# A ring of eight slots whose tiles the low parts overwrite, splits of 2048 columns, and side jobs moved behind other splits

## Chip, cores and metric

The kernel runs on one core of a Trainium2 chip. The metric is the device time of one execution in microseconds (us); lower is better.

## What is computed

The input x is (2, 64, 64, 32). It is normalised in groups and goes through two blocks, each added to its input. The first block is a spectral attention over patches of 8 x 8 pixels; it holds nearly all of the work, since its four weights have 2048 x 16384 elements each (537 MB in all, float32):

```python
xn = _ln(x, ln1_scale, ln1_bias)
q = _proj_heads(xn, Wq, bq)          # 8x8 patch convolutions to 8 heads of 32
k = _proj_heads(xn, Wk, bk)
v = _proj_heads(xn, Wv, bv)
out = irfft2(rfft2(_x_to_patch(q)) * rfft2(_x_to_patch(k)))
out = _ln(_patch_to_x(out), ln2_scale, ln2_bias)   # over the 32 channels
o = v * out
y = _patch_conv(o, Wo, bo)           # back to 32 channels
return y + x
```

The second block takes the 16 x 16 lowest modes of a transform of the 64 x 64 image through a complex matrix, adds a pointwise convolution and applies gelu.

## The kernel before

All tokens (128 patches) lie on the partitions. The weights are streamed once. A weight tile is 128 x 8192 floats; it comes in four loads of 128 x 2048 floats (1 MB), called pieces here. Q and K have one tile each for every channel d of 32, then V and O one tile each. The order of tiles is Q(0), K(0), Q(1), K(1) ... K(31), V(0), V(1), O(0), V(2), O(1) ... V(31), O(30), O(31). The first 64 tiles are the Q/K stage, the others the V/O stage.

TensorE multiplies in a reduced 32-bit format (f32r), so every weight is split: ScalarE copies it into `w_hi` with rounding (line 356), VectorE writes the remainder into `w_lo` (line 641), and TensorE makes three matmuls of 512 columns for each of 16 blocks of a tile (lines 897 to 899): high by high, low by high, high by low. The unit of splitting is a sub of 1024 columns, eight to a tile, two to a piece; `blocks` does the six matmuls of one sub.

What is kept in the on-chip memory and which wait lets it be reused:

- `ring`, four slots of 2048 floats for the raw weights. SP issues all loads; before a load into a slot it waits until `lo_done` says that VectorE has split what was there (line 286).
- `w_hi` and `w_lo`, eight entries of 1024 each in `arena`. ScalarE's copy waits for the load (`arrived`, one semaphore for each slot) and, by `mm_done`, for the matmuls of the sub eight before (line 355). VectorE waits for `hi_done`, TensorE for `lo_done` at every sub.

The sequence on each engine is written out by hand, and every engine works in that order. Beside the splits there are side jobs, put behind certain splits:

- Q/K stage, for each d: ScalarE takes the result of a tile out of its bank (`row_q`, `row_k`), TensorE turns it (`turn`), VectorE adds the bias (`q_col`, `k_col`), TensorE makes the spectrum (`q_spectrum`, `k_spectrum`), ScalarE copies the spectrum of Q (`q_spectrum` on ScalarE, three parts), VectorE multiplies the spectra (`product_re`, `product_im`), TensorE goes back (`back`), VectorE and ScalarE add up sums and squares (`centre`, `add_y`, `squares`, `add_sq`). The jobs for d run during the tiles of d and d + 1. In the first rounds ScalarE also fills `resid` (`resid_group`), and VectorE `x_lo` (`x_low`) and `resid` (`add_bo`).
- Between the stages the variance over the channels is finished on VectorE: `mean_and_variance`, a square root on ScalarE, `deviation` with a reciprocal of 512 columns.
- V/O stage, for each d: `v_out` takes V out of its bank, `turn_v` turns it, `norm` (two operations) and `scale_ln` normalise, `times_v` (two operations) multiplies, `o_high` on ScalarE and `o_low` on VectorE split the product into `o_hi` and `o_lo`, with which TensorE does O's tile. `o_high` waits until the tile of O before has been done, since it overwrites `o_hi`.

Into SP's stream of loads are put 2 MB of modes for the second block (ahead of V(24)) and the constants of the end, 1.6 MB (ahead of O(31), after the last `norm`). GpSimd works only in the second block.

Of the kernel before, what the change touches and what calls it, by code (L numbers as in the profile page):

```python
# [35 lines left out]
SLOTS, PIECE = 4, 4  # L36
SPLITS, SUB = 8, 2
# [79 lines left out]
def program(nc, x, Wq, Wk, Wv, Wo, bo, modes, conv_b, small_const, start_const, end_const, out):  # L117
# [4 lines left out]
    with ctx:  # L122
# [6 lines left out]
        def need(eng, semaphore, value):  # L129

            if not isinstance(value, int) or value > 0:
# [5 lines left out]
        split_size = SPLITS * SUB * 512  # L137
        arena = sb("arena", [128, 2 * split_size])
        w_hi, w_lo = (nc.alloc_sbuf_tensor_at(n, [128, SPLITS, SUB * 512], f32r, offset=arena_at + i * 4 * split_size)
                      for i, n in enumerate(("w_hi", "w_lo")))  # L140
# [3 lines left out]
        ring = sb("ring", [128, SLOTS, PIECE * 512])  # L144
# [23 lines left out]
        flat = ring[:, :, :].rearrange("p a b -> p (a b)")  # L168
# [43 lines left out]
        def scratch(n):  # L212
            place[0] += n
            assert place[0] <= 2 * split_size
            return arena[:, place[0] - n:place[0]]
# [63 lines left out]
        subs_before = lambda tile: 2 * SUBS * tile[0] + SUBS * tile[1]  # L279
        TOTAL_SUBS = subs_before((2 * DIM, 0))  # L280
# [64 lines left out]
        def _(act):  # L345
# [3 lines left out]
            def split(tile, u):  # L349
                r, odd = tile  # L350
                m = subs_before(tile) + u
                slot = u // 2
                if u % 2 == 0:
                    act.wait_ge(arrived[slot], 16 * (2 * r + odd + 1))
                need(act, mm_done, m - SPLITS + 1)
                s_.activation(w_hi[:, u % SPLITS, :], ring[:, slot, bass.ts(u % 2, SUB * 512)],  # L356
                              ACT.Copy).then_inc(hi_done, 1)
# [12 lines left out]
            for u in range(2):  # L370
                split((0, 0), u)
# [3 lines left out]
            for u in range(2, 4):  # L375
                split((0, 0), u)
# [47 lines left out]
            def qk(d, before):  # L424

                for u in range(SUBS):
                    if before or u >= 4:
                        split((d, 0), u)
                    if before == 1:
                        resid_group(u)  # L430
                    if u == 3 and before > 2:
                        squares(d - 2)
                    if u in (5, 6) and before:
                        q_spectrum(d - 1, u - 5)
                    if u == 7 and before:
                        row_k(d - 1)
                for u in range(SUBS):
                    split((d, 1), u)
                    if before == 1:
                        resid_group(SUBS + u)  # L440
                    if u == 0 and before:
                        q_spectrum(d - 1, 2)
                    if u == 7:
# [24 lines left out]
            for u in range(SUBS):  # L468
                split(V_FIRST, u)
                if u == 1:  # L470
                    squares(DIM - 2)
                if u == 2:
                    for part in range(3):
                        q_spectrum(DIM - 1, part)
                if u == 4:
                    row_k(DIM - 1)
            for u in range(SUBS):
                split(v_tile(1), u)
                if u == 2:
                    squares(DIM - 1)  # L480
                if u == 3:
                    act.wait_ge(col_turned, 2 * DIM)
                    v_out(0, subs_before(v_tile(1)))
                if u == 4:
                    act.wait_ge(dve_step, DVE_VAR)
                    s_.activation(prod_im[:, :], sum_sq[:, :], ACT.Sqrt).then_inc(act_step, 1)
                if u == 5:
                    scale_ln(0)
            o_high(0, 0)

            def o_part(d, acc=Q_ACC):

                for u in range(SUBS):
                    split(o_tile(d - 1), u)
                    if u == 3:
# [651 lines left out]
```

## Time and profile before

| what | us |
|---|---|
| median of three runs | 1760.9 (1757.22 to 1762.01) |
| the profiled execution | 1762.3 |
| its span, first to last instruction | 1760.5 |
| TensorE (PE) busy | 1677.5 |
| VectorE (DVE) busy | 1521.1 |
| ScalarE (ACT) busy | 1239.1 |
| loads: 543.22 MB read, mean over the span | 309 GB/s |

Engines are named PE (TensorE's matmuls), PEld (its weight loads, which run beside them), DVE, ACT, POOL (GpSimd) and SP. L641 is line 641 of the kernel. A row's busy time counts the instructions' own durations; matmuls overlap in their rows, so that their pace is read from start to start. "<-" names what ended the idle time ahead of an instruction. PEclk is the granted clock of TensorE as a share of full speed. DMA share is the mean busy share of the core's 16 DMA engines.

### The profile page before, as it was taken

What the parts mean: (1) busy time and instruction counts of PE and PEld (TensorE: products, weight loads), DVE (VectorE), ACT (ScalarE), POOL (GpSimd) and SP (SyncE); (2) the same over time, 40 slices, a digit from 0 to 9 for tenths busy, and PEclk for the clock granted to TensorE, in tenths of its full rate; (3) what the DMA queues carried; (4) which work ended last, traced back from release to release, by engine and by line L of the source; (5) the groups of instructions that cost most, each with busy time, mean ns of one, the idle gap of its engine ahead of it and who ended that gap; (6) DMA issues with size and microseconds to landing.
All of it is one profiled execution on the core that took longest, in us unless ns stands there. A gap on an engine that the chain in (4) does not pass through costs nothing.

```text
span 1760.5 us, 23926 instructions
## 1 busy us (share of the span) xinstructions
PE 1677.5 (95%) x7286; PEld 1310.9 (74%) x7286; DVE 1521.1 (86%) x1580; ACT 1239.1 (70%) x1384; POOL 18.8 (1%) x26
## 2 busy tenths in 40 slices
PE   2999999999999999999989999999999998999988
PEld 2777777777777777777757777777777776777676
DVE  7888888888888888888888999999999987998673
ACT  4877777777777777777656777777777767777521
POOL 0000000000000000000000000000000000000021
PEclk9999999999999999999989999999999998999889
DMA  4988888888888888888858999999999999999600
GB/s 188 362 319 313 332 313 314 326 321 310 322 325 313 317 331 310 315 328 313 307 193 328 358 351 352 356 358 352 356 360 355 359 334 360 353 346 352 245 1 25
DMA packets 75268, 544.51 MB, mean 309 GB/s; under 512 B 8370, under 2 KB 8499, under 8 KB 9396
## 3 DMA queue, kind: packets, MB, share of 16 engines
q1 hardware_dynamic: 74964, 543.02, 82.9%
q10 hardware_dynamic: 288, 1.28, 0.2%
q8 instruction: 9, 0.15, 0.0%
q14 instruction: 7, 0.06, 0.0%
HBM read 543.22 MB, written 1.05 MB: 309 GB/s over the span
## 4 chain that ended last, share of the span: by engine, by line
PE 58%; DMA 19%; DVE 11%; issue 6%; ACT 5%; DVEq 0%; POOL 0%; SPq 0%; ACTq 0%; POOLq 0%
PE bank L897 16%; PE bank L899 15%; PE bank L898 15%; DMA ring<-in_L_conv_Wo 9%; DMA ring<-in_L_conv_Wv 9%; DVE w_lo L641 7%; ACT w_hi L356 4%; PE bank L927 2%; PE bank L916 2%; PE bank L932 2%; PE bank L922 2%; PE bank L933 2%; PE bank L1064 1%; DVE prod_re L752 1%; DVE prod_im L648 1%
## 5 line engine op out<-in xcount | busy, mean ns | idle before, releaser
L641 DVE TENSOR_TENSOR w_lo<-ring,w_hi 128x1024 fp32r<-128x1024 f32 x1024 | 1212.8, 1221 | 159.3 <-ACT w_hi L356 152.8
L356 ACT ACTIVATE w_hi<-ring 128x1024 fp32r<-128x1024 f32 x1024 | 1049.8, 1054 | 374.0 <-PE bank L899 211.8
L897 PE MATMUL bank<-w_hi,x_hi 128*128 128x512 f32 x1536 | 650.8, 424 | 20.1 <-DVE w_lo L641 19.7
L899 PE MATMUL bank<-w_hi,x_lo 128*128 128x512 f32 x1536 | 603.7, 393 | 0.0
L898 PE MATMUL bank<-w_lo,x_hi 128*128 128x512 f32 x1536 | 603.4, 393 | 0.0
L897 PEld LDWEIGHTS bank<-w_hi,x_hi 128*128 128x128 f32 x1536 | 290.6, 189 | 110.7 <-DVE w_lo L641 45.4
L898 PEld LDWEIGHTS bank<-w_lo,x_hi 128*128 128x128 f32 x1536 | 291.0, 189 | 78.2 <-issue 23.0
L899 PEld LDWEIGHTS bank<-w_hi,x_lo 128*128 128x128 f32 x1536 | 290.3, 189 | 62.9
L897 PE MATMUL bank<-w_hi,o_hi 128*128 128x512 f32 x512 | 212.4, 415 | 13.5 <-DVE w_lo L641 12.7
L898 PE MATMUL bank<-w_lo,o_hi 128*128 128x512 f32 x512 | 202.0, 395 | 0.0
L899 PE MATMUL bank<-w_hi,o_lo 128*128 128x512 f32 x512 | 202.0, 394 | 0.0
L897 PEld LDWEIGHTS bank<-w_hi,o_hi 128*128 128x128 f32 x512 | 97.4, 190 | 59.1 <-DVE w_lo L641 36.3
L899 PEld LDWEIGHTS bank<-w_hi,o_lo 128*128 128x128 f32 x512 | 97.2, 190 | 21.7
L898 PEld LDWEIGHTS bank<-w_lo,o_hi 128*128 128x128 f32 x512 | 97.6, 191 | 17.7 <-issue 0.2
L648 DVE TENSOR_TENSOR col_buf<-bank,small 128x512 f32<-128x512 f32 x64 | 43.8, 684 | 1.1 <-PE bank L916 1.1
L395 ACT ACTIVATE row_buf<-bank 128x512 f32<-128x512 f32 x64 | 40.8, 637 | 0.8
L916 PE MATMUL bank<-const,row_buf 128*128 128x128 f32 x256 | 38.4, 273 | 2.0 <-ACT row_buf L395 2.0
L916 PEld LDWEIGHTS bank<-const,row_buf 128*128 128x128 f32 x256 | 31.7, 140 | 10.4 <-ACT row_buf L395 2.4
L927 PE MATMUL bank<-col_buf,const 128*128 128x512 f32 x64 | 32.7, 593 | 0.6 <-DVE col_buf L648 0.6
L922 PE MATMUL bank<-col_buf,const 128*128 128x512 f32 x64 | 32.8, 593 | 0.5 <-DVE col_buf L648 0.5
L933 PE MATMUL bank<-prod_im,const 128*128 128x512 f32 x64 | 32.7, 592 | 0.0
L932 PE MATMUL bank<-prod_re,const 128*128 128x512 f32 x64 | 32.6, 591 | 0.0
(139 smaller groups left out, 754.9 us busy)
## 6 DMA issues: line engine op xcount, KB each, us to landing
ring<-in_L_conv_Wq SPq DMA_DIRECT2D x128, 1024.0 KB, 4.8
ring<-in_L_conv_Wk SPq DMA_DIRECT2D x128, 1024.0 KB, 4.9
ring<-in_L_conv_Wv SPq DMA_DIRECT2D x128, 1024.0 KB, 7.2
ring<-in_L_conv_Wo SPq DMA_DIRECT2D x128, 1024.0 KB, 7.2
store<-in_L_conv_kernel SPq DMA_DIRECT2D x1, 2048.0 KB, 19.1
store<-in_end_const SPq DMA_DIRECT2D x1, 1556.0 KB
store<-in_x SPq DMA_DIRECT2D x2, 512.0 KB, 7.4
store<-in_L_conv_bo ACTq DMA_DIRECT2D x1, 1024.0 KB, 9.4
```

Of the source, the lines that this page charges most:

```text
L356: s_.activation(w_hi[:, u % SPLITS, :], ring[:, slot, bass.ts(u % 2, SUB * 512)], ACT.Copy).then_inc(hi_done, 1)
L395: s_.activation(to_chunks(row_buf), from_tile(acc), ACT.Copy).then_inc(row_ready, 1)
L641: v.tensor_tensor(w_lo[:, u % SPLITS, :], ring[:, u // 2, bass.ts(u % 2, SUB * 512)], w_hi[:, u % SPLITS, :].bitcast(f32), ALU.subtract).t ...
L648: return v.tensor_tensor(chunks(out_), chunks(bank[COL][:, :]), b.unsqueeze(2).to_broadcast([128, CH, TOK]), ALU.add)
L897: t_.matmul(acc, a_hi, hi, start=start, stop=False)
L898: t_.matmul(acc, a_hi, lo, start=False, stop=False)
L899: last = t_.matmul(acc, a_lo, hi, start=False, stop=stop)
L916: last = t_.transpose(bank[COL][:, bass.ts(j, 128)], row_buf[:, bass.ts(j, 128)], ident)
L922: t_.matmul(bank[Q_SPEC][:, :], fwd, col_buf[:, :], start=True, stop=True).then_inc(q_spec_mm, 1)
L927: t_.matmul(bank[K_SPEC][:, :], fwd, col_buf[:, :], start=True, stop=True).then_inc(k_spec_mm, 1)
L932: t_.matmul(bank[BACK][:, :], inv_re, prod_re[:, :], start=True, stop=False)
L933: t_.matmul(bank[BACK][:, :], inv_im, prod_im[:, :], start=False, stop=True).then_inc(back_mm, 1)
```

## The change

Three things are changed together; the amount of memory stays the same.

1. `ring` gets eight slots of 2048, four for tiles with an even and four for tiles with an odd place in the pair (`UNITS * tile[1] + g`). `w_lo` is no buffer of its own any more but lies on `ring`: VectorE's subtraction overwrites the raw weights. So a slot is free when its matmuls are done, and SP waits for `mm_done` of the piece eight before, in place of `lo_done` of the piece four before. `arrived` has eight semaphores.
2. `w_hi` has four entries of 2048 in place of eight of 1024. One split does 2048 columns (`high` on ScalarE, `low` on VectorE, four each to a tile), and TensorE waits for `lo_done` at every second sub.
3. The side jobs get new places. Only V(0), V(1) and O change on TensorE (`k_spectrum(31)` behind sub 5, `back(31)` behind the first sub of V(1), `turn_v` behind sub 2 of O and sub 4 of V(1)). In a Q/K round ScalarE does all three parts of `q_spectrum` and `row_k` behind the third split of Q and `row_q` behind the third of K; VectorE does `k_col` behind all lows of Q, the products behind the second low of K, `q_col` behind all lows of K. In a V/O round ScalarE does `o_high` behind the second split of V, `v_out` behind the third of O and `scale_ln` behind the fourth; VectorE does `o_low` behind the second low of V, `norm` behind the second of O and `times_v` behind the fourth.

```diff
-SLOTS, PIECE = 4, 4
-SPLITS, SUB = 8, 2
+PIECE, UNITS = 4, 4
+UNIT = PIECE * 512
+SLOTS, HI_SLOTS = 8, 4
+SUB = 2
...
+        ring_size = SLOTS * UNIT
+        arena = sb("arena", [128, ring_size + HI_SLOTS * UNIT])
+        ring = arena[:, 0:ring_size].rearrange("p (s n) -> p s n", s=SLOTS)
+        w_lo = nc.alloc_sbuf_tensor_at("w_lo", [128, SLOTS, UNIT], f32r, offset=arena_at)
+        w_hi = nc.alloc_sbuf_tensor_at("w_hi", [128, HI_SLOTS, UNIT], f32r, offset=arena_at + 4 * ring_size)
...
-                need(sp, lo_done, subs_before(tile) + 2 * g - 2 * SLOTS + 2)
-                sp.dma_start(ring[:, g, :], src).then_inc(arrived[g], 16)
+                need(sp, mm_done, subs_before(tile) + 2 * g - 2 * SLOTS + 2)
+                slot = UNITS * tile[1] + g
+                sp.dma_start(ring[:, slot, :], src).then_inc(arrived[slot], 16)
...
+            def high(tile, g):
                 r, odd = tile
...
+                slot = UNITS * odd + g
+                act.wait_ge(arrived[slot], 16 * (r + 1))
+                need(act, mm_done, subs_before(tile) + 2 * g - 2 * HI_SLOTS + 2)
+                s_.activation(w_hi[:, g, :], ring[:, slot, :], ACT.Copy).then_inc(hi_done, 1)
...
             def qk(d, before):
...
+                for g in range(UNITS):
+                    if before or g >= 2:
+                        high((d, 0), g)
...
+                    if g == 1 and before > 2:
                         squares(d - 2)
...
+                    if g == 2 and before:
+                        for part in range(3):
+                            q_spectrum(d - 1, part)
                         row_k(d - 1)
...
+                for g in range(UNITS):
+                    high((d, 1), g)
...
+                    if g == 2:
                         row_q(d)
...
             def o_part(d, acc=Q_ACC):
...
+                for g in range(UNITS):
+                    high(o_tile(d - 1), g)
+                    if g == 2:
                         v_out(d, subs_before(o_tile(d - 1)), acc)
+                scale_ln(d)
...
             def v_part(d):
...
+                for g in range(UNITS):
+                    high(v_tile(d), g)
+                    if g == 1:
                         o_high(d - 1, subs_before(v_tile(d)))
...
+            def low(tile, g):
+                slot = UNITS * tile[1] + g
+                dve.wait_ge(hi_done, units_before(tile) + g + 1)
+                v.tensor_tensor(w_lo[:, slot, :], ring[:, slot, :], w_hi[:, g, :].bitcast(f32), ALU.subtract
+                                ).then_inc(lo_done, 1)
...
             def qk(d, before):
...
+                for g in range(UNITS):
+                    low((d, 0), g)
+                    if not before:
+                        x_low(g)
...
+                    if g == 0 and before > 1:
                         centre(d - 2, first=before == 2)
...
+                    if g == 1 and before > 2:
                         add_y(d - 2)
...
+                    if g == 2 and before > 2:
                         add_sq(d - 2)
...
+                if before:
+                    k_col(d - 1)
+                for g in range(UNITS):
+                    low((d, 1), g)
+                    if g == 1 and before:
                         product_re(d - 1)
                         product_im(d - 1)
+                q_col(d)
...
             def o_part(d):
...
+                for g in range(UNITS):
+                    low(o_tile(d - 1), g)
+                    if g == 1:
                         norm(d)
+                times_v(d)
...
+                for g in range(UNITS):
+                    low(v_tile(d), g)
+                    if g == 1:
                         o_low(d - 1)
                 o_part(d)
...
             def blocks(tile, u, places):
 
-                m = subs_before(tile) + u
-                pe.wait_ge(lo_done, m + 1)
+                g = u // 2
+                if u % 2 == 0:
+                    pe.wait_ge(lo_done, units_before(tile) + g + 1)
                 for k in range(SUB):
-                    hi, lo = (w[:, u % SPLITS, bass.ts(k, 512)] for w in (w_hi, w_lo))
+                    cols = bass.ts(SUB * (u % 2) + k, 512)
+                    hi, lo = w_hi[:, g, cols], w_lo[:, UNITS * tile[1] + g, cols]
```

## Rows read from the trace of the kernel before

**Rows 1.** The page's busy times by engine, and bytes moved in 40 equal slices.
```profile
PE 1677.5 (95%) x7286; PEld 1310.9 (74%) x7286; DVE 1521.1 (86%) x1580; ACT 1239.1 (70%) x1384; POOL 18.8 (1%) x26
...
GB/s 188 362 319 313 332 313 314 326 321 310 322 325 313 317 331 310 315 328 313 307 193 328 358 351 352 356 358 352 356 360 355 359 334 360 353 346 352 245 1 25
```

**Rows 2.** Stretches: length, busy by engine (x), PEclk, DMA share, GB/s.
```profile
352.00:440.00 88.00, 88.00 (x378) 68.23 (x377) 76.94 (x77) 67.42 (x77) 0.00 (x0) 1.00 0.84 315
968.00:1408.00 440.00, 430.50 (x1867) 339.10 (x1866) 407.55 (x394) 330.21 (x356) 0.00 (x0) 1.00 0.96 355
935.00:965.00 30.00, 29.97 (x134) 24.30 (x132) 27.59 (x27) 21.57 (x24) 0.00 (x0) 1.00 1.00 371
1655.00:1659.00 4.00, 4.00 (x11) 3.04 (x11) 4.00 (x5) 4.00 (x5) 0.00 (x0) 0.50 0.37 156
```

**Rows 3.** Groups by line, 200 to 800 us: busy, mean ns | idle <-releaser.
```profile
L641 DVE TENSOR_TENSOR w_lo<-ring,w_hi 128x1024 fp32r<-128x1024 f32 x366 | 437.7, 1222 | 73.1 <-ACT w_hi L356 73.0
L356 ACT ACTIVATE w_hi<-ring 128x1024 fp32r<-128x1024 f32 x366 | 384.5, 1056 | 147.8 <-PE bank L899 147.2
...
L681 DVE TENSOR_TENSOR sum_y<-sum_y,store 128x512 f32<-128x512 f32 x23 | 15.7, 684 | 0.0
```

**Rows 4.** The same groups for V/O, 1000 to 1600.
```profile
L356 ACT ACTIVATE w_hi<-ring 128x1024 fp32r<-128x1024 f32 x401 | 402.4, 1052 | 150.4 <-DMA ring<-in_L_conv_Wv 102.2 <-DMA ring<-in_L_conv_Wo 33.9 <-PE bank L899 13.6
...
L766 DVE TENSOR_TENSOR o_lo<-col_buf,o_hi 128x512 fp32r<-128x512 f32 x25 | 17.1, 684 | 0.0
...
L466 ACT ACTIVATE o_hi<-col_buf 128x512 fp32r<-128x512 f32 x25 | 15.4, 616 | 0.1
```

**Rows 5.** Timeline of PE, start and one Q/K round: start us, us.
```profile
36.88 0.80 PE L897 MATMUL bank<-w_hi,x_hi 128*128 128x512 f32 x1
...
502.02 1.02 PE L932 MATMUL bank<-prod_re,const 128*128 128x512 f32 x2
...
503.33 0.79 PE L897 MATMUL bank<-w_hi,x_hi 128*128 128x512 f32 x1
...
507.40 0.39 PE L899 MATMUL bank<-w_hi,x_lo 128*128 128x512 f32 x1
...
509.44 0.39 PE L899 MATMUL bank<-w_hi,x_lo 128*128 128x512 f32 x1
```

**Rows 6.** `k_spectrum` (line 927): ns min/median/max, first and last start.
```profile
L927 PE MATMUL bank<-col_buf,const x6: 590/592/697, 75.1 to 128.2; 128*128 128x512 f32 x6
...
L927 PE MATMUL bank<-col_buf,const x2: 591/591/591, 154.0 to 154.5; 128*128 128x512 f32 x2
```

**Rows 7.** Chain of work, V/O, 1217 to 1232: start us, us, what.
```profile
1217.93 7.71 DMA ring<-in_L_conv_Wo
1225.75 1.07 ACT w_hi L356
...
1229.37 7.50 DMA ring<-in_L_conv_Wv
```

**Rows 8.** Waits of PE in the first 110 us: us, times, longest.
```profile
PE bank L916 <- ACT row_buf L395: 2.0, 1, 2.0
```

**Rows 9.** Timeline of PE, DVE and ACT from Q/K to V/O.
```profile
881.22 0.39 PE L897 MATMUL bank<-w_hi,x_hi 128*128 128x512 f32 x1
...
886.72 0.68 DVE L648 TENSOR_TENSOR col_buf<-bank,small 128x512 f32<-128x512 f32 x1
...
916.37 0.68 DVE L766 TENSOR_TENSOR o_lo<-col_buf,o_hi 128x512 fp32r<-128x512 f32 x1
...
934.46 0.63 ACT L466 ACTIVATE o_hi<-col_buf 128x512 fp32r<-128x512 f32 x1 [4.57 <-PE bank L899]
```

**Rows 10.** Timeline of ACT and PE at the last O tile.
```profile
1651.14 0.63 ACT L466 ACTIVATE o_hi<-col_buf 128x512 fp32r<-128x512 f32 x1 [6.04 <-PE bank L899]
...
1654.12 0.77 PE L897 MATMUL bank<-w_hi,o_hi 128*128 128x512 f32 x1 [3.08 <-DVE w_lo L641]
...
1659.80 0.42 PE L898 MATMUL bank<-w_lo,o_hi 128*128 128x512 f32 x1
```

More of the change, by code:

```diff
@@ L369, in _ @@
             last.then_inc(gn_ready, 1)
-            for u in range(2):
-                split((0, 0), u)
+            high((0, 0), 0)
             for g in range(4):
@@ L374, in _ @@
                 s_.activation(sq[:, 512 * g:512 * g + 512], xn[:, 512 * g:512 * g + 512], ACT.Square).then_inc(xn_squared, 1)
-            for u in range(2, 4):
-                split((0, 0), u)
+            high((0, 0), 1)
             act.wait_ge(dve_step, LN_VAR)
@@ L517, in _ @@
             o_high(DIM - 1, subs_before(O_LAST))
-            for u in range(SUBS):
-                split(O_LAST, u)
+            for g in range(UNITS):
+                high(O_LAST, g)
             for n in range(NB):
@@ L719, in _ @@
             last = DIM - 1
-            for u in range(SUBS):
-                split(V_FIRST, u)
-                if u == 0:
+            for g in range(UNITS):
+                low(V_FIRST, g)
+                if g == 0:
                     centre(last - 1)
-                    q_col(last)
-                if u == 1:
                     add_y(last - 1)
-                if u == 3:
+                if g == 1:
                     add_sq(last - 1)
-                if u == 6:
-                    k_col(last)
-            product_re(last)
-            product_im(last)
+            k_col(last)
             def mean_and_variance():
@@ L766, in o_low @@
                 v.tensor_tensor(o_lo[:, :], col_buf[:, :], o_hi[:, :].bitcast(f32), ALU.subtract).then_inc(o_lo_ready, 1)
[L768 to L770 removed]
+            for g in range(UNITS):
+                low(v_tile(1), g)
+                if g == 0:
+                    product_re(last)
+                    product_im(last)
+                if g == 2:
                     centre(last)
                     add_y(last)
[L773 removed]
                     mean_and_variance()
[L775 to L780 removed]
+            deviation()
+            norm(0)
+            times_v(0)
             o_low(0)
             def o_part(d):
[L784 to L786 removed]
+                for g in range(UNITS):
+                    low(o_tile(d - 1), g)
+                    if g == 1:
                         norm(d)
[L788 to L789 removed]
+                times_v(d)
             o_part(1)
             with dve.Fori(2, DIM) as d:
[L793 to L795 removed]
+                for g in range(UNITS):
+                    low(v_tile(d), g)
+                    if g == 1:
                         o_low(d - 1)
@@ L798, in _ @@
             o_low(DIM - 1)
-            for u in range(SUBS):
-                split(O_LAST, u)
+            for g in range(UNITS):
+                low(O_LAST, g)
             dve.wait_ge(mm_done, TOTAL_SUBS)
@@ L978, in _ @@
                 blocks(v_tile(1), u, patch(K_ACC))
-                if u == 5:
+                if u == 0:
+                    back(DIM - 1)
+                if u == 4:
                     turn_v(0)
```

120 lines of the change are left out of this document (21 added, 99 removed).

## The prediction

> **What bounds the kernel now.** I read the page of the profile first: TensorE is busy for 95% of the span, and the line of moved bytes has two levels, about 320 GB/s up to the middle and about 355 after it [rows 1]. So there are two stages, and I read each by itself, in the table of stretches and then in the groups by line. In the Q/K stage TensorE is busy for 88.00 of 88 us while DMA is busy for 0.84 of it [rows 2]; ScalarE's pause before a split there is put down to TensorE (147.2 of 147.8 us, [rows 3]). TensorE sets that stage. In the V/O stage DMA is busy for 0.96 at 355 GB/s [rows 2], and ScalarE's pause is put down to the loads (102.2 + 33.9 of 150.4 us, [rows 4]). The chain of waits shows why: a load of 1 MB takes 7.7 us, then come the splits on ScalarE and VectorE, and only then the next load into that slot is issued, 1229.37 - 1217.93 = 11.4 us later [rows 7]. Four slots in 11.4 us are 2.9 us a load. The V/O stage is a ring of four slots that goes round, with DMA idle for some 4% of it. I call a load of 2048 columns a piece: 12 matmuls, four pieces a tile.
>
> **Prices.** Nine matmuls take 509.44 - 507.40 = 2.04 us [rows 5], 0.227 each: a piece takes TensorE 2.72 us, a tile 10.9. One round d of Q/K takes 26.3 us ((154.0 - 75.1) / 3, [rows 6]): 21.8 for two tiles and 4.5 for side work (`back` 1.7: 1.3 from its start to its successor's, whose own row is 0.4 longer than usual, [rows 5]; the other 2.8 I share out by estimate, 0.9 for each spectrum and 0.4 to 0.5 for each turn). One round of V/O needs 21.8 + 0.5 = 22.3 us of TensorE; DMA gives it 8 x 1.049 MB / 355 GB/s = 23.6 us.
>
> **Splits of 2048 columns.** No row shows one. On ScalarE 512 columns take 616 ns and 1024 take 1052 [rows 4]; the same slope gives 1.93 us, two calls would be 2.11. On VectorE 684 [rows 4] and 1222 [rows 3] give 2.29, two calls 2.44. I take 1.93 and 2.29, since straight lines through rows of the same engine are nearer than two whole calls. The low part overwriting its tile I cost at nothing: `sum_y` already overwrites its input in 684 ns, as the same size does elsewhere [rows 3, 4]. VectorE saves 0.15 us x 512, which is worth nothing by itself, as it is not what ends last. The price is latency: TensorE now waits for 1.93 + 2.29 = 4.2 us behind a landing instead of 1.05 + 1.22 = 2.3.
>
> **Q/K stage: 0 (0 to +6 us).** A gain is excluded, as TensorE has no idle time there [rows 2]. I laid one round out from the start of its Q tile (time 0), by the prices above: TensorE does three subs of 1.36, a turn to 4.6, three subs to 8.7, the k-spectrum to 9.6, two to 12.3; then K, two to 15.0, `back` to 16.7, one to 18.1, the turn to 18.6, three to 22.7, the q-spectrum to 23.6, two to 26.3. On ScalarE and VectorE a job starts when the one ahead of it in the written order is done and what it waits for is there. The highs wait for the matmuls of the piece four before: Q's last one starts at 0.9 (behind `row_k`, which needs the K tile's end), K's at 2.9, 6.0, 8.7 and 13.1 (behind `row_q`). The lows start at -6.8, -3.8, -0.8, 2.9 for Q and 5.9, 8.2, 11.9, 15.1 for K. What TensorE needs against what is ready: `row_k` at 4.1 against 0.9; the fourth low of Q at 9.5 against 5.2; `k_col`, now behind all four lows, at 8.7 against 5.9; the first low of K at 12.3 against 8.2; the products at 15.0 against 11.9; its last low at 23.6 against 17.4; `q_col`, now the last job of the round, at 22.7 against 19.5. The least slack is 2.8 us. SP's queue: a load now waits for the matmuls of the piece eight before, which end some 20 us ahead of its use; it lands in time. POOL's and ScalarE's DMA queues are not touched. So every moved job stays covered by TensorE; if a chain grew by more than 2.8 us, each us above it would be paid 31 times. I keep 0.2 us a round as the upper bound.
>
> **Start: -4 us (-5 to -2).** Now four pieces wait for TensorE and K's first load is issued only when the lows begin. After it eight are there. The first low is 2.29 - 1.22 = 1.1 us longer, so TensorE starts at 38.0 instead of 36.9 [rows 5], and its Q tile waits twice for `x_low` behind a longer low, 0.8 us in all. But `row_q` no longer stands behind a split that waits for its load (2.0 us now, [rows 8]), and K needs no wait. My layout puts the first k-spectrum at 71.0; it is at 75.1 now, and the rounds from there are steady [rows 6].
>
> **The turn from Q/K to V/O.** V's first matmul is at 881.2 [rows 9]; I count from there. VectorE runs one chain: `k_col`, products, `centre`, sums, reciprocal, `norm`, `times_v`, `o_low`. Now it starts at 5.5 and `o_low` starts at 35.2 [rows 9]. After the change `k_col` starts at 7.5, behind four lows whose last high stands behind `row_k`; the chain then holds four lows instead of nine half ones and its gaps close, so `o_low` starts at 32.8. The first O split begins then too: TensorE starts O at 32.8 + 1.9 + 2.3 = 37.0 (now 53.2 - 11.5 = 41.7, since O's end releases `o_hi` at 934.46, [rows 9]). By then TensorE has idled from 30.2. At the end of the kernel 3.1 us of idle were followed by 5.7 us at half speed (from 1654.12 to 1659.80, where the matmul rows fall from 0.77 to 0.42, [rows 10]; the granted clock in between is 0.50, 1.2 of 2.4 GHz, [rows 2]), so I add 2.8: the first O tile ends at 37.0 + 11.3 + 2.8 = 51.1 instead of 53.2.
>
> **V/O stage.** In the stall eight pieces land now (O's first tile and V's second), not four. The first slot is free at 42.1, with O's first piece done. From there 236 pieces and the 2 MB of modes must land before the last but one O tile ends; the modes cost (1651.14 - 934.46) - 30 x 23.6 = 7.8 us [rows 9, 10], which I keep. What is a piece worth? A slot is held from landing to matmul end, 1.9 + 2.3 + 2.7 + some 1.5 for order; of a round's 23 us some 14 remain, so five loads stand in the queue instead of 2.6 (7.7 / 2.9). Bounds: 2.95 us as now (no gain from depth); 2.83 if DMA is busy all the time (0.96 x 2.95; the 30 us at 935 to 965 ran at share 1.00 and 371 GB/s, [rows 2], the same). I take 2.87, nearer to the full queue, with a third of the way left because TensorE's 22.3 us a round leave only 0.4 us for irregular loads. Sum: 42.1 + 236 x 2.87 + 7.8 + 7.2 (last piece to matmul end) = 734.4. Now it is 1651.1 - 881.2 = 769.9. Gain 35.5 us (bounds 16.6 and 45). TensorE's own floor is 51.1 + 30 x 22.3 = 720.1, a gain of 49.8.
> Can TensorE keep 22.3? The tight place is each V tile: its third low stands behind `o_high`, which waits for the O tile's end. The last tile of now has the same chain with one short split of each kind, 3.08 us from the matmuls' end to the next [rows 10]; with the long ones it is 3.08 + (1.93 - 1.05) + (2.29 - 1.22) = 5.0, needed after four subs at 5.4. It holds, by 0.4. VectorE's round is 8 x 2.29 + 5 x 0.69 = 21.8, below 22.3.
>
> **End: +2 us.** O's last tile starts behind `o_high` and one split: 3.1 us idle now [rows 10], 5.0 then, by the chain just given. SP's end constants still wait for `norm` behind the second low; they and four pieces land in that tile's time, as now.
>
> **Sum.** -4 + 0 - 35.5 + 2 = -37.5. The profiled execution took 1762.3 us (span 1760.5 and 1.8 around it), 1.4 above the median of 1760.9: 1724.8, and I say 1725.
>
> **A rule on the link.** The V/O stage's level of 355 GB/s could be a ceiling of the link and not of the ring; it stood at 371 for 30 us [rows 2]. The Trainium skill, HBM Reference, Specifications (TRN2), gives a core about 358 GB/s as its share and about 425 when it streams alone. By the share a piece costs 2.93 us and the stage 749, a gain of 21, which is rival 1; by the figure for a lone core TensorE would be the bound, which is rival 2. Both are estimates from the Trainium skill, and the 371 lies between them.
>
> **Rivals.**
> 1. The link is full, or the queue stays shallow since slots are held longer: 2.95 us a piece, 42.1 + 696.2 + 7.8 + 7.2 = 753.3, gain 16.6, time 1744. For it: DMA busy for 0.96 already. Against: the 371 GB/s, and a chain that always goes by SP's wait for a low. Chance 0.19.
> 2. The pieces come faster and TensorE becomes the bound: 720.1, time 1710. For it: if loads need 22.3 us a round, 376 GB/s, just above what a row shows. Chance 0.11.
> 3. Slower: the third V low becomes the bound. The longer split stands between `o_high` and TensorE; slack is 0.4 us. To end 0.3% (5.3 us) above now the V/O rounds must take (769.9 + 5.3 + 2 - 51.1) / 30 = 24.2 us, 1.9 above 22.3, so the 5.0 us must be 7.3 or more (5.4 + 1.9). It decides from there, 30 times. Two whole calls on both engines give only 5.4, so it needs a cost that no row shows; time from 1768. Chance 0.06.
> My forecast has 0.64.
>
> **Range.** The forecast's own is 1715 to 1738 (2.835 to 2.92 us a piece, Q/K at most +3). To hold 8 of 10 it takes in part of both neighbours: 1709 to 1748. A measurement of this kernel tells 0.3% from no change. Faster 0.92, same 0.02, slower 0.06: only the third rival is not faster.
>
> **What would show it.** Right: the k-spectra begin near 71 and keep 26.3 us; V/O moves at 360 to 370 GB/s with DMA share 0.98 or more, rounds of 22.7 to 23.1 us, loads of 12 us or more to landing with SP waiting for matmuls; TensorE's waits for lows fall. Wrong: V/O still at 355 GB/s with the longer queue (rival 1); ScalarE waiting for TensorE there instead of loads (rival 2); TensorE waiting for a low at each V tile's middle (rival 3); rounds of Q/K above 26.5 us. The weakest numbers are the 2.87 us a piece and the 0.4 us of slack.

## The result and the profile after

The changed kernel takes 1708.5 us (median of four, 1705.7 to 1708.7) against 1761.5 for the kernel before beside it: a ratio of 0.9692, 95% interval 0.966 to 0.9725. I had said 1725 (1709 to 1748). The sign is right; the gain is 53 us where I had 37. The profiled execution took 1708.48 us with a span of 1706.7.

The page of the changed kernel: instructions, busy times by engine, moved bytes in 40 equal slices, and the shares of the chain that ended last.

```profile
span 1706.7 us, 21566 instructions
...
PE 1646.9 (96%) x7286; PEld 1315.1 (77%) x7286; DVE 1466.7 (86%) x1068; ACT 1171.2 (69%) x872; POOL 18.8 (1%) x26
...
GB/s 264 329 331 309 330 313 318 324 313 315 331 309 331 313 316 323 317 312 333 309 314 257 378 374 378 379 373 378 376 376 382 377 342 414 422 377 360 136 1 26
...
PE 94%; DVE 3%; issue 1%; ACT 1%; DMA 1%; POOL 0%; SPq 0%; DVEq 0%; ACTq 0%; POOLq 0%
```

The upper level of the bytes, about 351 to 360 GB/s in [rows 1], is now 373 to 382, with two slices at 414 and 422. The chain now lies on TensorE to 94% and on DMA to 1%. Before it was:

```profile
PE 58%; DMA 19%; DVE 11%; issue 6%; ACT 5%; DVEq 0%; POOL 0%; SPq 0%; ACTq 0%; POOLq 0%
```

The stretches of the changed kernel: length, busy time by engine (instructions), granted clock, DMA share, GB/s.

```profile
352.00:440.00 88.00, 88.00 (x379) 68.14 (x378) 74.34 (x51) 62.76 (x47) 0.00 (x0) 1.00 0.86 319
968.00:1056.00 88.00, 88.00 (x397) 72.83 (x396) 82.97 (x51) 65.56 (x45) 0.00 (x0) 1.00 0.97 378
968.00:1408.00 440.00, 440.00 (x1978) 364.18 (x1977) 414.80 (x257) 328.75 (x219) 0.00 (x0) 1.00 0.97 374
1412.00:1492.00 80.00, 80.00 (x360) 65.97 (x359) 74.45 (x47) 65.96 (x44) 0.00 (x0) 1.00 1.01 422
```

Q/K is what it was [rows 2]. In V/O TensorE has no idle time left: 1978 instructions in 440 us against 1867 in [rows 2]. The last row is the stretch behind the load of the modes: the same loads at 422 GB/s.

Its waits in V/O, 968 to 1408 (us in total, times, longest), and its loads there (KB each, median us from issue to landing):

```profile
ACT o_hi L465 <- PE bank L883: 70.6, 20, 3.5
ACT w_hi L358 <- PE bank L883: 25.6, 40, 1.0
DVE w_lo L634 <- ACT w_hi L358: 22.2, 20, 1.1
ACT row_buf L454 <- PE bank L883: 16.0, 20, 0.8
...
arena<-in_L_conv_Wv SPq DMA_DIRECT2D x80, 1024.0 KB, 4.8
```

ScalarE waited for loads in [rows 4]; now it waits for TensorE only, and TensorE for nobody.

Where the 53.8 us between the two profiled executions went (1762.3 - 1708.5), by four marks: the first `k_spectrum` (start), the second `o_hi` (end of the first O tile), the last `o_hi` (end of the last but one) and the end of the span. The `o_hi` rows of the changed kernel, first and last start, and its `k_spectrum`:

```profile
L465 ACT ACTIVATE o_hi<-col_buf x22: 632/633/634, 927.3 to 1394.4; 128x512 fp32r<-128x512 f32 x22
...
L465 ACT ACTIVATE o_hi<-col_buf x10: 629/634/635, 1394.4 to 1594.8; 128x512 fp32r<-128x512 f32 x10
...
L911 PE MATMUL bank<-col_buf,const x8: 590/590/591, 71.0 to 150.2; 128*128 128x512 f32 x8
```

- Start: 75.1 to 71.0, -4.1. Q/K keeps that distance to its end: the last `k_spectrum` of the Q/K rounds is at 864.0 before and 859.8 after.
- Turn: 934.5 to 927.3, of which the start has 4.1: -3.1.
- V/O: 1651.1 - 934.5 = 716.6 before, 1594.8 - 927.3 = 667.5 after: -49.1. That is 30 rounds of 22.25 us, with nothing over for the modes. Before, the steady rounds were 23.58 (934.5 to 1382.5, 19 rounds), which leaves 9.2 for the modes.
- End: 109.4 to 111.9, +2.5.

### The profile page after: what moved, and what is told of

The parts are those of the page before. It is cut to its first block, busy times and chain, and to the rows that moved or that the text cites. A ratio compares the mean times of both kernels' runs of the same rounds, so it can differ in the third digit from the quotient of the medians.

```text
span 1706.7 us, 21566 instructions
## 1 busy us (share of the span) xinstructions
PE 1646.9 (96%) x7286; PEld 1315.1 (77%) x7286; DVE 1466.7 (86%) x1068; ACT 1171.2 (69%) x872; POOL 18.8 (1%) x26
## 4 chain that ended last, share of the span: by engine, by line
PE 94%; DVE 3%; issue 1%; ACT 1%; DMA 1%; POOL 0%; SPq 0%; DVEq 0%; ACTq 0%; POOLq 0%
PE bank L881 27%; PE bank L883 27%; PE bank L882 27%; PE bank L900 2%; PE bank L906 2%; PE bank L911 2%; PE bank L916 2%; PE bank L917 2%; PE bank L1048 1%; PE bank L948 1%; PE bank L1005 1%; PE bank L1074 1%; DVE w_lo L634 1%; DMA store<-in_x 1%; PE bank L1012 0%
## 5 line engine op out<-in xcount | busy, mean ns | idle before, releaser
L634 DVE TENSOR_TENSOR w_lo<-arena,w_hi 128x2048 fp32r<-128x2048 f32 x512 | 1157.4, 2285 | 120.5 <-ACT w_hi L358 118.1
L358 ACT ACTIVATE w_hi<-arena 128x2048 fp32r<-128x2048 f32 x512 | 968.3, 1910 | 205.3 <-PE bank L883 196.9
L881 PE MATMUL bank<-w_hi,x_hi 128*128 128x512 f32 x1536 | 643.8, 419 | 1.9 <-DVE x_lo L621 1.9
L881 PE MATMUL bank<-w_hi,o_hi 128*128 128x512 f32 x512 | 204.9, 400 | 12.4 <-DVE w_lo L634 12.4
L465 ACT ACTIVATE o_hi<-col_buf 128x512 fp32r<-128x512 f32 x32 | 20.3, 633 | 110.5 <-PE bank L883 109.7
L394 ACT ACTIVATE row_buf<-bank 128x512 f32<-128x512 f32 x64 | 41.8, 653 | 55.8 <-PE bank L883 55.0
L454 ACT ACTIVATE row_buf<-bank 128x512 f32<-128x512 f32 x32 | 21.0, 655 | 19.3 <-PE bank L883 19.3
L399 ACT ACTIVATE bank<-store 128x512 f32 (+1 forms) x31 | 18.7, 602 | 22.5 <-DVE store L670 22.5
## 6 DMA issues: line engine op xcount, KB each, us to landing
store<-in_L_conv_kernel SPq DMA_DIRECT2D x1, 2048.0 KB, 14.7
```

What stands on the lines that cost most here:

```text
L358: s_.activation(w_hi[:, g, :], ring[:, slot, :], ACT.Copy).then_inc(hi_done, 1)
L394: s_.activation(to_chunks(row_buf), from_tile(acc), ACT.Copy).then_inc(row_ready, 1)
L634: v.tensor_tensor(w_lo[:, slot, :], ring[:, slot, :], w_hi[:, g, :].bitcast(f32), ALU.subtract).then_inc(lo_done, 1)
L881: t_.matmul(acc, a_hi, hi, start=start, stop=False)
```

## The experiments

The kernels are compared by the same marks: a V/O round where it is steady, the whole way from the second to the last `o_hi`, and the rest of the span behind it.

| kernel | ring | side jobs | splits | round | way of 30 rounds | rest | time |
|---|---|---|---|---|---|---|---|
| before | 4 | old | 1024 | 23.58 | 716.6 | 109.4 | 1757 to 1761 |
| ring alone | 8 | old | 1024 | 22.55 | 676.5 | 110.0 | 1719.1 |
| jobs alone | 4 | new | 1024 | 22.70 | 691.9 | 105.4 | 1727.1 |
| jobs and splits | 4 | new | 2048 | 23.29 | 714.3 | 110.9 | 1753.2 |
| ring and jobs | 8 | new | 1024 | 22.24 | 667.4 | 109.3 | 1704.2 |
| changed | 8 | new | 2048 | 22.25 | 667.5 | 111.9 | 1708.5 |

**The ring alone.** The slots of before become eight, with the low part in place; nothing else.

```diff
-                need(sp, lo_done, subs_before(tile) + 2 * g - 2 * SLOTS + 2)
-                sp.dma_start(ring[:, g, :], src).then_inc(arrived[g], 16)
+                need(sp, mm_done, subs_before(tile) + 2 * g - 2 * SLOTS + 2)
+                slot = 4 * tile[1] + g
+                sp.dma_start(ring[:, slot, :], src).then_inc(arrived[slot], 16)
```

> The kernel before with the ring of eight in-place slots alone; splits of 1024 columns and the places of the side jobs are those of before. Theory A (the loop of four slots, load to split to next load, held the V/O rounds; eight slots end it and TensorE bounds at the 22.25 us a round of the changed kernel): rounds of 22.3 us, 1708 to 1712 us. Theory A' (the same, but short splits keep VectorE at 16 x 1.220 + 5 x 0.69 = 23.0 us a round, which is then the bound): rounds of 22.9 to 23.2 us, 1728 to 1736 us, VectorE's pauses before a low part nearly gone. Theory C (split size or job order made the gain, not the ring): rounds of 23.4 us or more, 1750 to 1762 us.

Measured: 1719.1 us, ratio 0.9787 (0.9747 to 0.9828), rounds of 22.55. So the ring by itself brings 39 us, and theory C falls for the ring. But neither A nor A' has the number. Its groups in V/O, 968 to 1408 (busy, mean ns, idle), and its waits there:

```profile
L644 DVE TENSOR_TENSOR w_lo<-arena,w_hi 128x1024 fp32r<-128x1024 f32 x313 | 360.3, 1218 | 0.0
...
DVE prod_im L651 <- PE bank L968: 20.6, 20, 1.0
PEld bank L901 <- DVE w_lo L644: 8.7, 20, 0.4
```

A' was made from the mean durations, and these overlap: 313 low parts keep VectorE busy for 360.3 us, 1.15 each and not 1.22, so its round is 21.8 us (16 x 1.15 + 5 x 0.68) and no bound. What is left is the order: once a round VectorE waits 1.0 us in `times_v` for `turn_v`, which stands behind sub 4 of the O tile, and TensorE then waits 0.4 us for a low part. The moved jobs take this away (below).

**Jobs and splits without the ring.** The changed kernel with four slots, a `w_lo` of its own and the old release.

```diff
-SLOTS, HI_SLOTS = 8, 4
+SLOTS, HI_SLOTS = 4, 4
...
-                need(sp, mm_done, subs_before(tile) + 2 * g - 2 * SLOTS + 2)
+                need(sp, lo_done, units_before(tile) + g - SLOTS + 1)
```

> The changed kernel with the old ring: four slots, a low part in a buffer of its own, the next load released by the low part; splits of 2048 columns and the new places of the side jobs stay. Theories A and A' (the ring was the bound): the loop is as long as before or longer, since a load waits for 1.91 + 2.29 us of split instead of two short ones that overlap: rounds of 23.2 to 24.5 us, DMA at 340 to 360 GB/s, 1750 to 1785 us. Theory C (split size and job order): rounds of 22.3 us, 1708 to 1715 us.

Measured: 1753.2 us, ratio 0.9971 (0.9944 to 0.9997), rounds of 23.29 at 358 GB/s. The number is A's, but not for A's reason alone: the next run shows that a gain of the jobs and a cost of the long splits cancel here.

**The side jobs alone.** The kernel before with all jobs in the new places, in Q/K, at the turn and in V/O, and nothing else (an excerpt of VectorE's Q/K round; the V/O part stands in the next two). I took this for the control run.

```diff
-                    if u == 2 and before:
-                        q_col(d - 1)
...
+                if before:
+                    k_col(d - 1)
...
+                q_col(d)
```

> The kernel before with only the side jobs in the new places (each behind the second of two short splits where the changed kernel has it behind a long one); ring of four and splits of 1024 columns as before. Theories A and A': V/O rounds stay at 23.4 to 23.6 us, the Q/K rounds at 26.3, the turn may gain or lose 2 us: 1755 to 1765 us. Theory C with the order as the cause: 1720 us or less.

Measured: 1727.1 us, ratio 0.9835 (0.9792 to 0.9879): 31 us less with the old ring. None of the theories had that. The V/O rounds are 22.70 at 368 GB/s. Of the 37.1 us between its profiled execution and that of before, 8.4 lie ahead of the second `o_hi` (926.1 against 934.5: the start and the turn), 24.7 in the 30 rounds and 4.0 behind the last `o_hi`. The gap to the run before it also says what the long splits cost in a ring of four: 26 us, since the low part that frees the slot ends later.

A cause for the part in V/O is seen on VectorE's timeline of the kernel before (start us, us, line, operation, count):

```profile
1221.17 0.68 DVE L766 TENSOR_TENSOR o_lo<-col_buf,o_hi 128x512 fp32r<-128x512 f32 x1
1221.77 1.22 DVE L641 TENSOR_TENSOR w_lo<-ring,w_hi 128x1024 fp32r<-128x1024 f32 x1
1224.35 6.19 DVE L641 TENSOR_TENSOR w_lo<-ring,w_hi 128x1024 fp32r<-128x1024 f32 x5 [1.37 <-ACT w_hi L356]
1230.47 0.69 DVE L752 TENSOR_TENSOR prod_re<-store,sum_y 128x512 f32<-128x512 f32 x1
1231.19 0.69 DVE L754 TENSOR_TENSOR prod_re<-prod_re,sum_sq 128x512 f32<-128x512 f32 x1
1231.80 3.49 DVE L641 TENSOR_TENSOR w_lo<-ring,w_hi 128x1024 fp32r<-128x1024 f32 x3
```

`o_lo` stands between the two halves of a piece, `norm` (1230.47 to 1231.80) between the halves of the next tile's second piece, `times_v` likewise between those of its fourth. The next load into a slot waits for the second half, so each job is added to the time that a slot is held: 0.68 + 1.33 + 1.33 = 3.3 us a round over 8 pieces, 0.42 a piece. A slot goes round in half a V/O round: 11.79 us before, 11.35 with the jobs moved, 0.44 less. Two runs take this apart.

**Three jobs of VectorE, V/O alone.**

```diff
-                    if u == 2:
+                    if u == 3:
                         norm(d)
-                    if u == 6:
+                    if u == 7:
                         times_v(d)
...
-                    if u == 4:
+                    if u == 3:
                         o_low(d - 1)
```

> The kernel before with three of VectorE's side jobs moved in the V/O rounds alone, norm from behind sub 2 to behind sub 3, times_v from 6 to 7, o_low from 4 to 3, so that none stands between the two halves of a piece; all else as before. Theory D (in the ring of four a side job between the halves holds back the low part that releases the slot: 0.68 + 1.33 + 1.33 us a round over 8 pieces, 0.42 us on each of two loops of 11.8 us): V/O rounds of 22.7 us instead of 23.6, about 25 us less, 1730 to 1737 us. Rival E (the new places on ScalarE and TensorE, v_out, scale_ln and turn_v, are what shortened the rounds in the run with only the jobs moved): rounds of 23.5 us, 1755 to 1762 us.

Measured: 1737.5 us, ratio 0.9882 (0.985 to 0.9913), rounds of 22.79 (933.7 to 1389.4, 20 rounds). The rounds are theory D's to 0.1 us; the time, 20 us less, is just above what it said. Over the 30 rounds (933.7 to 1625.9) it is 24.4 us less.

**The jobs of ScalarE and TensorE, V/O alone.**

```diff
-                    if u == 3:
+                    if u == 5:
                         v_out(d, subs_before(o_tile(d - 1)), acc)
-                    if u == 5:
+                    if u == 7:
                         scale_ln(d)
...
                     blocks(o_tile(d - 1), u, output())
-                    if u == 4:
+                    if u == 2:
                         turn_v(d)
```

> The kernel before with only the other side jobs of the V/O rounds moved: on ScalarE v_out from behind sub 3 to behind sub 5 and scale_ln from 5 to 7, on TensorE turn_v from behind sub 4 to behind sub 2; VectorE's jobs as before. Theory D: rounds stay at 23.4 to 23.6 us, 1752 to 1762 us. Rival E: rounds of 22.7 us, 1730 to 1737 us.

Measured: 1747.9 us, ratio 0.9932 (0.9908 to 0.9957), rounds of 23.28. So D has the larger part, 0.8 us a round, and E alone gives 0.3. The two do not add up: all jobs together give 0.9 a round, and over the 30 rounds 24.7 us against the 24.4 of VectorE's three jobs alone. That 20 + 9 us come near the 31 of all jobs is chance, for part of the 31 lies in the start, the turn and the end. Which of the three moves makes the 0.3 was not tried.

**Ring and jobs, short splits.** The changed kernel with splits of 1024 columns.

```diff
-                s_.activation(w_hi[:, g, :], ring[:, slot, :], ACT.Copy).then_inc(hi_done, 1)
+                s_.activation(w_hi[:, u % SPLITS, :], ring[:, slot, bass.ts(u % 2, SUB * 512)],
+                              ACT.Copy).then_inc(hi_done, 1)
```

> The changed kernel with splits of 1024 columns: ring of eight in place and the new places of the side jobs, the only part left out is the long splits. If the long splits are worth nothing once the ring is deep (VectorE has 16 x 1.15 + 5 x 0.68 = 21.8 us of work a round with short ones, below TensorE's 22.25): V/O rounds of 22.25 us, and a shorter wait at the turn and ahead of the last O tile, 1699 to 1708 us. If VectorE needs the long splits to keep up: rounds of 22.5 us or more, 1712 to 1722 us.

Measured: 1704.2 us, ratio 0.9693 (0.9662 to 0.9724), rounds of 22.24. The long splits bring nothing here. By the ratios, each to its own runs of before, the two kernels can't be told apart (0.9693 and 0.9692). The traces have the short splits some 4 us ahead: 1.8 at the end of the first O tile (925.5 against 927.3; TensorE waits 5.9 us at the turn in place of 7.4) and 2.6 behind the last `o_hi` (a wait of 3.1 us in place of 5.0).

**What the link gives.** TensorE and VectorE are relieved in V/O until the loads must end last: the kernel leaves out one of the three products and the low parts of half of each piece.

```diff
+                    if leave_out[0]:
+                        two = u % 2 == 0
+                        last = t_.matmul(acc, a_hi, hi, start=start, stop=stop and not two)
+                        if two:
+                            last = t_.matmul(acc, a_hi, lo, start=False, stop=stop)
+                        continue
...
+            width[0] = UNIT // 2
```

> The changed kernel; in the V/O stage the product of the low part of the tokens with the high part of the weights is left out, and the low parts are made and used for the first half of each piece only, so that TensorE has 6 matmuls a piece instead of 12 and VectorE half its splitting. The loads are the same. Theory A (the link gives 420 GB/s where the queue is deep, as for 80 us behind the load of the modes): V/O rounds of 19.9 to 20.3 us at 415 to 422 GB/s, 1630 to 1650 us. Theory B (my prediction: a busy share of 0.96 means that the link gives 371 GB/s at most, 2.83 us a piece): rounds of 22.2 to 22.7 us, 1700 to 1720 us.

Measured: 1628.5 us in one execution. The stretch of its V/O stage ahead of the modes, and its `o_hi` there:

```profile
931.00:1300.00 369.00, 253.32 (x965) 163.10 (x966) 238.44 (x240) 314.87 (x204) 0.00 (x0) 1.00 1.01 422
...
L465 ACT ACTIVATE o_hi<-col_buf x20: 612/616/637, 931.7 to 1310.0; 128x512 fp32r<-128x512 f32 x20
```

19 rounds of 19.91 us at 422 GB/s for 369 us, 2.49 us a piece. Theory B, the ground of my forecast, falls. The same row shows why it looked sound: the DMA share is 1.01 here, 0.97 at 378 GB/s in the changed kernel and 0.96 at 355 before. The share hardly moves while the bytes rise by 19%. A share of 1.00 carried 370 GB/s (355 / 0.96) before and 418 (422 / 1.01) here.

**How many slots are needed.** The changed kernel with n of its eight slots in use at a time.

```diff
-                need(sp, mm_done, subs_before(tile) + 2 * g - 2 * SLOTS + 2)
+                need(sp, mm_done, subs_before(tile) + 2 * g - 2 * 5 + 2)
```

> The changed kernel in which a load waits for the matmuls of the piece four before instead of eight before, so that four of the eight slots are in use at a time. Theory A (a slot goes round load 4.8 us, high 1.91, low 2.29, twelve matmuls 2.72 and the waits between them, 12.5 to 13.5 us in all, and a piece costs that by the number of slots, or TensorE's 2.78 where that is more): 3.1 to 3.4 us a piece, V/O rounds of 25 to 27 us, 1790 to 1880 us with what Q/K loses. Rival (the depth is not what counts, the release or the place of the buffers is): rounds of 22.3 us, 1706 to 1715 us.

> The changed kernel with five slots in use at a time. Theory A: 12.5 to 13.5 us over five slots is 2.5 to 2.7 us a piece, just below TensorE's 2.78, so rounds of 22.3 to 23 us, 1708 to 1735 us. Rival (every slot up to the eighth counts, as a longer queue at the link): rounds of 23 us or more, and six slots slower than eight by 10 us or more.

> The changed kernel with six slots in use at a time. Theory A: 12.5 to 13.5 us over six slots is 2.1 to 2.25 us a piece, well below TensorE's 2.78, so nothing is lost: rounds of 22.25 us, 1704 to 1712 us. Rival (every slot up to the eighth counts): rounds of 22.6 us or more, 1718 us or more.

Measured: 1926.0, 1718.0 and 1712.1 us with four, five and six, one execution each. `o_hi` with four, with five, and the stretch behind the load of the modes with five and with six:

```profile
L465 ACT ACTIVATE o_hi<-col_buf x16: 612/614/629, 1024.9 to 1397.7; 128x512 fp32r<-128x512 f32 x16
```

```profile
L465 ACT ACTIVATE o_hi<-col_buf x22: 632/634/636, 928.7 to 1395.8; 128x512 fp32r<-128x512 f32 x22
...
1412.00:1492.00 80.00, 71.63 (x312) 58.72 (x311) 65.58 (x42) 56.20 (x38) 0.00 (x0) 0.94 0.95 355
```

```profile
1412.00:1492.00 80.00, 74.58 (x327) 61.26 (x326) 68.42 (x43) 59.06 (x40) 0.00 (x0) 0.96 0.97 380
```

With four, a round is 24.85 us, 3.11 a piece: a loop of 12.4 us over four slots, just below the 12.5 to 13.5 expected. The time missed its range upwards because Q/K fell behind too, 29.9 us a round. With four slots freed by the low part (jobs and splits, above) Q/K has TensorE busy for 88.00 of 88 us, so there it is the release by the low part (in a buffer of its own) that makes four slots enough. With five the steady rounds are already 22.24. What slots six to eight are worth is seen in the last two rows alone: with five TensorE idles for some 8 us behind the 2 MB of modes, with six for 5, with eight for none.

One thing stays open. In every run with four slots freed by the low part a load takes 6.9 to 7.3 us to landing in V/O; in every run freed by the matmuls, with four slots too, it takes 4.8 in the steady rounds with all matmuls. By an estimate from these, loads of 4.8 us would have shortened the old loop from 11.8 to 9.4 us, 2.35 a piece, and TensorE would have been the bound with four slots. So the gain of the ring is shown for the three things together (eight slots, low part in place, release by the matmuls). How much of it is the number of slots and how much the shorter way to landing is not shown: eight slots freed by the low part were not run.

**A faster version.** Ring, jobs, short splits, and the last O tile served first: its loads ahead of the end constants, its first two splits ahead of `o_hi` and `o_lo`, the matmuls on the last bias behind the tile.

```diff
+            tile_rows(O_LAST, Wo, DIM - 1)
             sp.wait_ge(ln_centred, DIM)
             sp.dma_start(endc, end_const).then_inc(end_in, 16)
...
+            for u in range(2):
+                split(O_LAST, u)
             o_high(DIM - 1, subs_before(O_LAST))
```

> Ring of eight, new places of the jobs and short splits (the version at 1704 us), with the last O tile served first: its loads stand ahead of the end constants in SP's queue, its first two splits ahead of o_hi and o_lo, and the four matmuls on the last bias stand behind the tile. TensorE waited 3.1 us for the first low part there and then ran 6 us at the lower clock. If o_hi and o_lo alone are left of that wait: about 1.7 to 2.0 us of wait, 1 to 4 us less in all, 1700 to 1703 us. If the later end constants stretch the tail instead: 1704 to 1710 us.

Measured: 1694.4 us, ratio 0.9633 (0.9612 to 0.9654), ahead of both. The gain over 1704 is larger than expected. In part that is the clock, which stays up. First the changed kernel from 1594 to 1606, then this one:

```profile
1594.00:1598.00 4.00, 0.73 (x4) 0.27 (x2) 1.40 (x2) 3.17 (x3) 0.00 (x0) 0.88 1.01 428
1598.00:1602.00 4.00, 2.27 (x6) 1.82 (x6) 4.00 (x3) 3.62 (x3) 0.00 (x0) 0.50 0.56 233
1602.00:1606.00 4.00, 4.00 (x15) 2.96 (x13) 4.00 (x2) 1.15 (x1) 0.00 (x0) 0.76 0.00 0
```

```profile
1594.00:1598.00 4.00, 2.57 (x11) 2.15 (x12) 3.06 (x4) 3.98 (x5) 0.00 (x0) 1.00 0.00 0
1598.00:1602.00 4.00, 4.00 (x19) 3.30 (x19) 4.00 (x4) 2.34 (x3) 0.00 (x0) 1.00 0.00 0
1602.00:1606.00 4.00, 4.00 (x20) 3.30 (x19) 0.53 (x1) 0.00 (x0) 0.00 (x0) 1.00 0.00 0
```

A wait of 5.0 us was followed by the lower clock (0.50, 1.2 of 2.4 GHz), one of 1.5 us was not. The other part shows where VectorE starts its statistics on the finished tile. First the version at 1704, whose last `o_hi` is at 1592.9, then this one, with 1594.0:

```profile
1616.83 3.27 DVE L808 BATCH_NORM_STATS2 stat<-bank 128x6 f32<-128x128 f32 x16 [13.15 <-PE bank L901]
```

```profile
1606.53 3.69 PE L1010 MATMUL bank<-store 1*128 1x512 f32 x8
...
1606.64 3.26 DVE L810 BATCH_NORM_STATS2 stat<-bank 128x6 f32<-128x128 f32 x16 [4.11 <-PE bank L903]
```

From the last `o_hi` to the statistics it is 23.9 us there and 12.6 here. Of these 11.3 the shorter wait is 1.6 (3.1 against 1.5). The matmuls on the last bias, 5.0 us inside the tile there, now run beside the statistics, for which TensorE had waited 3.5 us. What is left, some 4.7, goes with the clock (0.70 on the average of that tile there, 1.00 here). The two spans differ by 7.7 only, for the last `o_hi` is 1.1 later here and the way behind the statistics 2.5 longer. An earlier try, the changed kernel with only the first split of the first and of the last O tile moved ahead, fell short:

> The changed kernel with the first split of the first and of the last O tile (high and low part) moved ahead of that tile's o_hi, o_lo work, so that TensorE finds it ready. TensorE waits 7.4 us for a low part at the turn and about 5.0 at the end now; what stays is the o_hi and o_lo work itself. If the order alone makes these waits: 4 to 7 us less, 1701 to 1705 us. If the wait is for o_hi and o_lo anyway (the first split then only delays them by up to 4.2 us): 1708 to 1712 us.

It took 1705.3 us (1701.1 to 1713.6), ratio 0.9718 (0.9683 to 0.9753), which can't be told from the changed kernel. Its last wait fell from 5.0 to 4.3 us only. ScalarE's timeline there:

```profile
1593.00 1.91 ACT L358 ACTIVATE w_hi<-arena 128x2048 fp32r<-128x2048 f32 x1 [7.55 <-DMA arena<-in_L_conv_Wo]
1594.82 0.61 ACT L465 ACTIVATE o_hi<-col_buf 128x512 fp32r<-128x512 f32 x1
```

The early split stood 7.55 us waiting for its load, which SP issues behind the end constants, and `o_hi` stood behind it. So the loads had to be moved too.

## Why the prediction was right and wrong

- *What bounds Q/K and V/O.* Right for Q/K. For V/O the loop through the old ring was right in so far as the new ring alone brings 39 us; why its loads took 7.2 us to landing stays open. And I took the 11.4 us of [rows 7], a place without a side job between the halves, for the whole loop. The mean is 11.8, and some 0.4 of it are VectorE's jobs. In a ring of four the new places alone are worth some 25 us in V/O. I priced the jobs only where they could hurt (the tight place, VectorE's round). In the changed kernel this is hidden, because TensorE bounds with either order but for 0.3 us a round.
- *Splits of 2048.* 1.91 us and 2.29 measured for 1.93 and 2.29. In place costs nothing, as said.

```profile
L634 DVE TENSOR_TENSOR w_lo<-arena,w_hi 128x2048 fp32r<-128x2048 f32 x512 | 1157.4, 2285 | 120.5 <-ACT w_hi L358 118.1
L358 ACT ACTIVATE w_hi<-arena 128x2048 fp32r<-128x2048 f32 x512 | 968.3, 1910 | 205.3 <-PE bank L883 196.9
```

- *Q/K: 0.* Right: 26.3 us a round ((149.8 - 71.0) / 3; 150.2 in the row under the result is the second of a pair), TensorE 88.00 of 88.
- *Start: -4, first spectrum at 71.0.* 71.0 measured, but the terms that I gave (+1.1, +0.8, -2.0 and K's wait without a price) do not add up to it. The wait for `row_q` is gone, as said. TensorE's first weight matmul came at 37.5 and not 38.0, its waits for `x_low` are 1.9 us and not 0.8, and I left out the clock: before, it was at 0.66 behind TensorE's pause. That the sum came out to 0.1 us is luck. Rows of the kernel before; after, TensorE is busy for 5.00 us in both stretches at clock 1.00:

```profile
50.00:55.00 5.00, 3.12 (x14) 2.25 (x12) 4.79 (x5) 3.75 (x5) 0.00 (x0) 1.00 1.00 357
55.00:60.00 5.00, 4.91 (x17) 3.98 (x18) 3.42 (x3) 3.75 (x7) 0.00 (x0) 0.66 1.01 424
```

- *The turn.* V begins at about 877.1 (881.2 less the 4.1). Counted from there, predicted and measured: `k_col` 7.5 and 6.6, `o_low` 32.8 and 32.4, O's first matmul 37.0 and 36.6, end of the first O tile 51.1 and 50.2. The half-speed stretch behind the stall is there too (granted clock 0.52 from 914 to 918). Rows of the changed kernel, in this order:

```profile
883.73 0.68 DVE L641 TENSOR_TENSOR col_buf<-bank,small 128x512 f32<-128x512 f32 x1
...
909.46 0.69 DVE L750 TENSOR_TENSOR o_lo<-col_buf,o_hi 128x512 fp32r<-128x512 f32 x1 [0.70 <-ACT o_hi L465]
...
913.69 0.76 PE L881 MATMUL bank<-w_hi,o_hi 128*128 128x512 f32 x1 [7.42 <-DVE w_lo L634]
914.25 0.63 PE L882 MATMUL bank<-w_lo,o_hi 128*128 128x512 f32 x1
...
927.28 0.63 ACT L465 ACTIVATE o_hi<-col_buf 128x512 fp32r<-128x512 f32 x1 [3.54 <-PE bank L883]
```

- *V/O: the step that failed.* It is the price of a piece, 2.87 us: "2.83 if DMA is busy all the time (0.96 x 2.95)". I read the busy share as headroom, and the 371 GB/s of one stretch as its proof, so the forecast and both its bounds lay above TensorE's 2.78. The link gives 2.49 a piece, so TensorE bounds, at 2.78. The term 236 x 2.87 = 677 was 21 us too much against 236 x 2.78 = 656. But with TensorE as the bound the sum from the first free slot does not hold any more: 42.1 + 656 + 7.2 would be 705. What was measured is 50.2 to the end of the first O tile and 667.5 for 30 rounds, 717.7 where I had 734.4. These 16.7 us are the whole miss; start and end were right to 0.5. The queue of five loads, 12 us to landing, did not come about either: 4.8 us in the steady rounds. I had a slot held for some 8 us behind the landing; since TensorE bounds, it is held for 22.2 - 4.8 = 17.4, and few loads are under way. Behind the modes the medians are 8.6 and 9.2.
- *The modes, 7.8 us, "which I keep".* They cost nothing: the loads behind them come at 422 GB/s, and eight slots hold enough work meanwhile. With five or six slots part of the cost comes back. This was the second wrong term. As written, 716.7 - 30 x 23.6 is 8.7; the 7.8 is from 23.63, and the steady rounds of 23.58 give 9.2.
- *The tight place of each V tile.* Held: TensorE waits for no low part in V/O.
- *End: +2.* +2.5; the wait ahead of the last O tile is 5.0 us, as worked out.

```profile
1599.73 0.77 PE L881 MATMUL bank<-w_hi,o_hi 128*128 128x512 f32 x1 [5.00 <-DVE w_lo L634]
```

- *The range.* Its 1715 to 1738 is reckoned from 1760.9 - 37.5 = 1723.4, the forecast itself from 1762.3; the two bases are 1.4 us apart.

So rival 2 came true (1710 us, chance 0.11), with its sign, ScalarE waiting for TensorE, and the floor that I had worked out for it: 720.1 us from V's start against 1594.8 - 877.1 = 717.7. I had called 376 GB/s "just above what a row shows"; the kernel ran at 374 to 378. The Trainium skill, HBM Reference, Specifications (TRN2), has about 425 GB/s for a core that streams alone; this core alone held 422 for 369 us, so that figure was the one that applies here, not the share of 358.

## What to carry to other kernels

A DMA share near 1 did not say here that the link was full (0.96 at 355 GB/s, 1.01 at 422): before a ceiling is priced from it, find a stretch with a long queue and read its GB/s, or take work from the other engines until the loads end last. Where the loop through a ring is the bound, everything between landing and release counts, side jobs between two halves of a piece too: moving three of them behind the release brought 20 us here, the new ring 39. Size the ring for the odd large transfer and not for the steady round alone, where five slots did as well as eight.

## What the runs showed of the hardware

- The same 1 MB loads on the same queue filled the share of DMA (0.95 to 1.01) at 355, 378 and 422 GB/s. With a ring of four freed by the low part they took 7.2 us to landing at 355 to 368 GB/s; with eight slots 4.8 us at 378; with four slots freed by the matmuls also 4.8, at 332 and a share of 0.90; with eight and TensorE relieved 14.7, at 415 to 422. So the way to landing does not tell the rate by itself. What stretches the loads in the first case stays open.
- The rows of VectorE's low parts of 1024 columns overlap back to back: 1218 ns each by their mean, 1151 by the time that 313 of them kept it busy. VectorE's round added up from means, 23.0 us, was 5% too long (21.8).
